# Second global attention: head groups summed in one compact result, and another order of the bank-7 products

### What is the reference?

```python
def _L2_attn_ref(x, Wqkv, bqkv, Wout, bout):
    n_heads = 16
    B, L, D = x.shape
    head_dim = D // n_heads
    qkv = (x @ Wqkv + bqkv).reshape(B, L, 3, n_heads, head_dim)
    q, k, v = (qkv[:, :, 0], qkv[:, :, 1], qkv[:, :, 2])
    scores = jnp.einsum('bqhd,bkhd->bhqk', q, k) / math.sqrt(head_dim)
    pos = jnp.arange(L)
    bias = -jnp.abs(pos[None, :] - pos[:, None]).astype(jnp.float32)
    slopes = jnp.asarray(_alibi_slopes(n_heads))
    scores = scores + slopes[None, :, None, None] * bias[None, None]
    probs = jax.nn.softmax(scores, axis=-1)
    out = jnp.einsum('bhqk,bkhd->bqhd', probs, v).reshape(B, L, D)
    return out @ Wout + bout
```

### Which lines change?

The values v are stored with a stride of 136 instead of 128 for each head group, so that the 32 columns that a head's product reads have its 8 features at 8 times the group's number, and zeros elsewhere. The value products of the 4 head groups then add up in the same accumulation in bank 6, each group filling its own 8 rows in 32. The full 128-row result is copied to SBUF once for each sequence, and the output projection is one product for each tile of 128 tokens, with its weights reordered on the way in. v is written by two additions instead of one. On TensorE the three bank-7 products of steps 1, 3 and 5 move from the end of the step to behind the scores, with the same waits but one; on ScalarE the copy of the transposed input moves ahead of the copies of the transposed probabilities.

```diff
-        wo, bo, bv = sb("a2_wo", [P, G, D]), sb("a2_bo", [P, D]), sb("a2_bv", [P, D])
+        wo, bo, bv = sb("a2_wo", [P, D]), sb("a2_bo", [P, D]), sb("a2_bv", [P, D])
...
-        v = sb("a2_v", [P, 2, TPS, HEADS, R])
+        v = sb("a2_v", [P, 2, TPS, G * (P + HD)])
...
-        attT = sb("a2_attT", [P, 2, G, LEN])
+        attT = sb("a2_attT", [P, 2, LEN])
...
                         mm.then_inc(scored, 1)
+                    if s == 1 and seq(1):
...
+                            mm = pe.transpose(bank[7][:, t * P:(t + 1) * P], stage[:, t, :], core.ident[:])
+                        mm.then_inc(turned, 1)
+                    if s == 3 and seq(1):
...
+                            mm = pe.matmul(bank[7][:, t * D:(t + 1) * D], xT[:, slot, t * P:(t + 1) * P], wv[:], start=True, stop=True)
+                        mm.then_inc(v_made, 1)
+                    if s == 5 and seq(-1):
+                        b, slot = sequence(b0, k, -1), (k // 8 - 1) % 2
+                        pe.wait_ge(attT_ready, b + 1)
+                        if has(-1):
+                            pe.wait_ge(qk_ready, b0 * G + ((k + 1) // 2 + 1))
+                        for t in range(TPS):
+                            mm = pe.matmul(bank[7][:, t * D:(t + 1) * D], attT[:, slot, t * P:(t + 1) * P], wo[:], start=True, stop=True)
+                        mm.then_inc(out_made, 1)
                     if has(3):
...
-                        if reused(4, 2):
-                            pe.wait_ge(attT_ready, b0 * G + (k - 4) // 2)
+                        if g == 0 and seq(-1 if k % 8 >= 4 else -2):
+                            pe.wait_ge(attT_ready, sequence(b0, k - 4, 0))
                         for j in range(TPS):
                             for c in range(G):
-                                mm = pe.matmul(bank[6][c * R:(c + 1) * R, 0:LEN], v[:, slot, j, G * g + c, :],
-                                               probT[:, (k - 5 + c // 2) % 4, c % 2, j, :], start=j == 0, stop=j == TPS - 1)
+                                mm = pe.matmul(bank[6][c * R:(c + 1) * R, 0:LEN], v[:, slot, j, g * P + c * R:g * P + (c + 1) * R],
+                                               probT[:, (k - 5 + c // 2) % 4, c % 2, j, :], start=g == 0 and j == 0,
+                                               stop=g == G - 1 and j == TPS - 1)
                         mm.then_inc(attended, 1)
-                    if s == 1 and seq(1):
...
-                    if s == 3 and seq(1):
...
-                    if s == 5 and seq(-1):
...
-                        pe.wait_ge(attT_ready, G * b + G)
...
-                            for g in range(G):
-                                mm = pe.matmul(bank[7][:, t * D:(t + 1) * D], attT[:, slot, g, t * P:(t + 1) * P], wo[:, g, :],
-                                               start=g == 0, stop=g == G - 1)
-                        mm.then_inc(out_made, 1)
...
-                        nc.vector.tensor_tensor(v[:, slot, :, :, 0:HD], bank[7][:, 0:LEN].rearrange("p (t h f) -> p t h f", t=TPS, f=HD),
-                                                bv[:, None, :].rearrange("p a (h f) -> p a h f", f=HD).to_broadcast([P, TPS, HEADS, HD]),
-                                                ALU.add).then_inc(v_ready, 1)
+                        for t in range(TPS):
+                            spread = v[:, slot, t, :].rearrange("p (g n) -> p g n", g=G)[:, :, 0:P]
+                            made = nc.vector.tensor_tensor(spread.rearrange("p g (c r) -> p g c r", c=G)[:, :, :, 0:HD],
+                                                           bank[7][:, t * D:(t + 1) * D].rearrange("p (g c f) -> p g c f", g=G, c=G),
+                                                           bv[:].rearrange("p (g c f) -> p g c f", g=G, c=G), ALU.add)
+                        made.then_inc(v_ready, 1)
...
                         e.then_inc(expd, 1)
+                    if s == 1 and seq(1):
...
+                        nc.scalar.copy(xT[:, slot, :], bank[7][:, 0:LEN]).then_inc(xT_ready, 1)
                     if has(3):
...
-                    if has(4) and k % 2 == 1:
-                        g, slot = (k - 4) % 8 // 2, (k - 4) // 8 % 2
+                    if has(4) and (k - 4) % 8 == 7:
+                        slot = (k - 4) // 8 % 2
...
-                        nc.scalar.copy(attT[:, slot, g, :], bank[6][:, 0:LEN]).then_inc(attT_ready, 1)
-                    if s == 1 and seq(1):
...
-                        nc.scalar.copy(xT[:, slot, :], bank[7][:, 0:LEN]).then_inc(xT_ready, 1)
+                        nc.scalar.copy(attT[:, slot, :], bank[6][:, 0:LEN]).then_inc(attT_ready, 1)
...
-    arrays["L2_wo"] = heads_apart(inputs["L2_attn_Wout"].T).transpose(2, 1, 0)
+    arrays["L2_wo"] = inputs["L2_attn_Wout"].T.reshape(D, 4, 4, 8).transpose(2, 1, 3, 0).reshape(P, D)
```

More of the change, by code:

```diff
@@ L1136, in step @@
                         mm.then_inc(scored, 1)
[L1137 to L1147, removed]
-                    if has(4) and k % 2 == 1:
-                        u, g, slot = pair(b0, k, 4), (k - 4) % 8 // 2, (k - 4) // 8 % 2
-                        pe.wait_ge(probT_ready, u + 1)
-                        if reused(4, 2):
-                            pe.wait_ge(attT_ready, b0 * G + (k - 4) // 2)
-                        for j in range(TPS):
-                            for c in range(G):
-                                mm = pe.matmul(bank[6][c * R:(c + 1) * R, 0:LEN], v[:, slot, j, G * g + c, :],
-                                               probT[:, (k - 5 + c // 2) % 4, c % 2, j, :], start=j == 0, stop=j == TPS - 1)
-                        mm.then_inc(attended, 1)
                     if s == 1 and seq(1):
@@ L1180, in step @@
                         for t in range(TPS):
-                            for g in range(G):
-                                mm = pe.matmul(bank[7][:, t * D:(t + 1) * D], attT[:, slot, g, t * P:(t + 1) * P], wo[:, g, :],
-                                               start=g == 0, stop=g == G - 1)
+                            mm = pe.matmul(bank[7][:, t * D:(t + 1) * D], attT[:, slot, t * P:(t + 1) * P], wo[:], start=True, stop=True)
                         mm.then_inc(out_made, 1)
+                    if has(3):
+                        u, a = pair(b0, k, 3), (k - 3) % 2
+                        pe.wait_ge(prob_ready, u + 1)
+                        if reused(3, 1):
+                            pe.wait_ge(probT_ready, u)
+                        for h in range(2):
+                            for j in range(TPS):
+                                for t in range(TPS):
+                                    mm = pe.transpose(bank[4 + h][:, j * LEN + t * P:j * LEN + (t + 1) * P],
+                                                      prob_n[:, a, h, t, j * P:(j + 1) * P], core.ident[:])
+                        mm.then_inc(flipped, 1)
+                    if has(4) and k % 2 == 1:
+                        u, g, slot = pair(b0, k, 4), (k - 4) % 8 // 2, (k - 4) // 8 % 2
+                        pe.wait_ge(probT_ready, u + 1)
+                        if g == 0 and seq(-1 if k % 8 >= 4 else -2):
+                            pe.wait_ge(attT_ready, sequence(b0, k - 4, 0))
+                        for j in range(TPS):
+                            for c in range(G):
+                                mm = pe.matmul(bank[6][c * R:(c + 1) * R, 0:LEN], v[:, slot, j, g * P + c * R:g * P + (c + 1) * R],
+                                               probT[:, (k - 5 + c // 2) % 4, c % 2, j, :], start=g == 0 and j == 0,
+                                               stop=g == G - 1 and j == TPS - 1)
+                        mm.then_inc(attended, 1)
                 in_line(pe, step)
@@ L1273, in step @@
                         e.then_inc(expd, 1)
+                    if s == 1 and seq(1):
+                        b, slot = sequence(b0, k, 1), (k // 8 + 1) % 2
+                        act.wait_ge(turned, b + 1)
+                        if seq(-1):
+                            act.wait_ge(qk_made, G * (b - 1))
+                        nc.scalar.copy(xT[:, slot, :], bank[7][:, 0:LEN]).then_inc(xT_ready, 1)
                     if has(3):
```

### Where does the old version spend its time?

The page is one execution under the profiler, slowest core; times in us unless marked ns, Lnnn a source line. Parts: engine busy times, 40 slices in busy tenths (PEclk is TensorE's granted clock), DMA queues, the critical chain, the costliest instruction groups (busy, mean ns, idle before and its releaser), DMA issues. The chain is left out here.

```text
span 6354.2 us, 216931 instructions
## 1 busy us (share of the span) xinstructions
PE 5636.0 (89%) x81715; PEld 4619.0 (73%) x81736; DVE 4406.7 (69%) x10812; ACT 3388.2 (53%) x9489; POOL 2576.8 (41%) x2581
## 2 busy tenths in 40 slices
PE   5855589978998999899989998999999959898988
PEld 2243456657887888788878877887788758898988
DVE  6648466668886888688868886887788753333333
ACT  2624246655664666466646665665566524444444
POOL 0000034436773777377737763775477500000000
PEclk9975789999998999899989999999999988898989
DMA  0000000002221222122212221222122200000000
GB/s 14 1 8 3 14 1 1 1 5 79 65 65 42 65 65 66 42 65 66 66 43 65 65 59 49 66 66 67 42 65 65 58 18 1 15 0 15 0 15 13
DMA packets 258354, 241.77 MB, mean 38 GB/s; under 512 B 57536, under 2 KB 251600, under 8 KB 254688
## 3 DMA queue, kind: packets, MB, share of 16 engines
q1 hardware_dynamic: 257632, 230.97, 13.6%
HBM read 39.92 MB, written 2.10 MB: 7 GB/s over the span
## 5 line engine op out<-in xcount | busy, mean ns | idle before, releaser
L1684 POOL TENSOR_TENSOR w_rope<-w_by_cos,w_by_sin 128x512 f32<-128x512 f32 x768 | 976.4, 1271 | 70.5 <-DVE w_by_sin L1616 70.5
L1678 POOL TENSOR_TENSOR w_unit<-w_rope,w_inv_norm 128x512 f32<-128x512 f32 x768 | 800.8, 1043 | 277.6 <-issue 228.6
L1512 PE MATMUL banks<-w_w,w_xT 128*128 128x256 f32 x3072 | 798.2, 383 | 14.2 <-DVE w_by_sin L1616 14.2
L1730 ACT COPY w_v<-banks 128x256 f32<-128x256 f32 x768 | 285.8, 372 | 971.3 <-PE banks L1591 971.3
L1615 DVE TENSOR_TENSOR w_by_cos<-banks,w_cos 128x512 f32<-128x512 f32 x768 | 531.0, 691 | 271.9 <-ACT w_square L1701 266.2
L1668 POOL TENSOR_TENSOR w_prob_n<-w_prob,w_inv_total 128x256 f32<-128x256 f32 x768 | 480.3, 625 | 532.5 <-DVE w_inv_total L1651 523.5
L2206 ACT ACTIVATE m_hid<-banks,m_bias 128x256 f32<-128x256 f32 x1024 | 429.1, 470 | 383.1 <-PE banks L2173 376.6
L1512 PEld LDWEIGHTS banks<-w_w,w_xT 128*128 128x128 f32 x3072 | 527.7, 192 | 60.4 <-DVE w_by_sin L1616 19.8
L2236 DVE SCALAR_TENSOR_TENSOR x<-banks,m_comb,x 128x128 f32 (+1 forms) x512 | 156.0, 346 | 586.0 <-PE banks L2183 586.0
L1591 PE MATMUL banks<-w_w,w_xT 128*128 128x128 f32 x3072 | 549.1, 302 | 7.8 <-ACT w_xT L1692 5.0
L1581 PEld LDWEIGHTS banks<-w_probT,w_v_win 64*64 64x64 f32 x24576 | 430.9, 135 | 129.1 <-issue 129.0
(11 more groups left out here) (432 smaller groups left out, 11566.0 us busy)
## 6 DMA issues: line engine op xcount, KB each, us to landing
w_v_win<-w_v SPq DMA_DIRECT2D x2688, 64.0 KB, 2.0
w_v_win<-w_v SPq DMA_DIRECT2D x384, 32.0 KB, 1.9
w_w<-in_r_w SPq DMA_DIRECT2D x7, 1536.0 KB, 6.4
m_w<-in_m_w SPq DMA_DIRECT2D x8, 1024.0 KB, 5.8
w_wo<-in_r_wo SPq DMA_DIRECT2D x7, 1024.0 KB, 8.1
g_w<-in_g_w SPq DMA_DIRECT2D x6, 384.0 KB, 3.1
out_x<-x SPq DMA_DIRECT2D x1, 2048.0 KB, 8.7
g_w<-in_g_w SPq DMA_DIRECT2D x6, 192.0 KB, 3.0
```

Of the source, the lines that this page charges most:

```text
L1512: mm = pe.matmul(bank[a][:, t * 2 * P:(t + 1) * 2 * P], xT[:, slot, t * P:(t + 1) * P], w[:, hp, 0:2 * P], start=True, stop=True)
L1678: nc.gpsimd.tensor_tensor(unit[:, a].rearrange("p (g f) -> p g f", f=HD2), rope[:, a].rearrange("p (g f) -> p g f", f=HD2), inv_norm[:, a, ...
L1684: nc.gpsimd.tensor_tensor(rope[:, a], by_cos[:, a], by_sin[:, a], ALU.add).then_inc(roped, 1)
```

### What were the times without the change?

| what | value |
|---|---|
| median of 3 runs | 6350.7 us (6348.31 to 6354.74) |
| time of the profiled execution | 6356.03 us |
| span of its trace | 6354.2 us |
| TensorE busy over the span (PE) | 5636.0 us, 89% |
| VectorE busy (DVE) | 4406.7 us, 69% |
| ScalarE busy (ACT) | 3388.2 us, 53% |
| GpSimd busy (POOL) | 2576.8 us, 41% |
| mean granted TensorE clock | 0.933 |

### Faster or slower?

The kernel now needs 0.68% less time.

The kernel after takes 6307.9 us (median of 4 runs, 6304.5 to 6310.7) against 6350.2 us before: ratio 0.9932, 95% interval 0.9915 to 0.9949, that is 32 to 54 us less. The time went from the third attention. From TensorE's first query and key product to the copy of the stream with which the next layer begins, it took 607.7 us before (815.1 to 1422.8 us) and 557.9 us after (813.7 to 1371.6 us): 49.8 us less. The layers behind it, which are unchanged, took 4931.4 us to the end of the span before and 4935.8 us after.

What follows compares the result with a forecast made beforehand. TensorE was taken to set the pace, busy 94.79 of 100 us in the changed stretch. Output products 24.6 plus waits 27.9 minus 4 kept back made 48.5 us less, about 6302 us, 8 times in 10 between 6291 and 6318 us.

Steps and rivals of the forecast that it cites:

- three waits: TensorE, ahead of the query and key product: xT copy, v addition and one unnamed; all 27.9 us removed by the order.
- Fewer output products: Output projection on TensorE: three of four head-group products go, three quarters of 32.8 us busy time, 24.6 us.
- Two of three waits gone: TensorE's waits for the xT copy, 8.8 us, and without a named releaser, 9.4 us: covered by transposes and value products.
- the wait of 9.4 us without a named releaser: TensorE, ahead of the query and key product: by its place behind the output products, the addition into x; removed.
- The third wait: TensorE's wait for the addition that makes v: 9.7 us, removed because 2.13 us of work covers VectorE's maximum and addition.
- The allowance of 4 us for waits that come back: TensorE in the changed stretch: 4 us kept for waits returning at the edges or where an engine arrives late.
- The way to a slower kernel: Bank-7 products too early, each standing about 1.3 us: 62 us against 52.5 won, 6360 us; slower by over 0.2%: 0.02.

### Why was the prediction right, and where its terms were off?

The forecast was 6302 us, with 6291 to 6318 us as range; 6307.9 us were measured. TensorE was named as what sets the pace of the third attention, and the forecast was 48.5 us less: 24.6 us of output products and 27.9 us of three waits, with 4 us kept back for waits that come again. In the traces the third attention (the stage, from its first query and key product to the copy of the stream at the next layer) lost 49.8 us, from 607.7 to 557.9 us; the median of the kernel fell by 42.3 us.

**The main cause** is that TensorE, which was busy for 94.8 of 100 us there, has less to do and stands less: it now stands for 2.25 instead of 5.21 us in 100. At full clock a sequence takes 32.64 us instead of 35.69 us. The order alone (bank-7 products directly behind the scores) gives 1.78 us of that, the compact result alone (one output product for each tile instead of four) 1.28 us; measured apart, the two add up to the whole.

**Fewer output products: right in kind, sized too high.** Three quarters of the line's 32.8 us busy time, 24.6 us, were to fall away. In the order of the kernel before, the 16 instructions of a sequence took 2.05 us, and with the compact result the 4 that are left took 0.71 us, so 1.34 us in a sequence went, 16 x 1.34 = 21.4 us. That is 0.11 us for each instruction taken away, so about 0.26 us of the group stay whatever their number (worked out from these two lengths), and a quarter of the products takes more than a quarter of the busy time.

**Two of three waits gone: right.** Behind each bank-7 product there now stand transposes and, in these odd steps, value products, about 2 us of work, in which the engine that reads the result can be done. The wait for the copy of the transposed input fell from 8.8 to 0.6 us, and the wait of 9.4 us without a named releaser to nothing. That the latter belonged to the addition into the stream was read from its place, and rightly: in the trace of the kernel before, that addition ended at 1029.08 us and the product that waits for it in the code began at 1029.19 us. With the compact result alone the wait stayed at 9.4 us, with the order alone it went, so it hangs on the place of the output product and not on its length.

**The third wait: wrong.** The wait for the v addition (9.7 us) was to go the same way, since VectorE can do its maximum of 1.22 us and the addition within the 2.1 us. It stayed at 10.4 us. The step that failed is the assumption that the addition waits only for the v product: it also waits until the value products have read the old v in the same buffer, two sequences back, and their last one stood at the end of the very same step. In the step that was read, VectorE was ready at 1031.28 us and stood 1.25 us for it. So the transposes and value products behind the v product could not cover the addition. With the value products ahead of the transposes in this one step, and nothing else changed, the wait fell from 10.4 to 1.5 us, a sequence from 32.64 to 31.81 us and the kernel's median from 6307.9 to 6294.4 us. The allowance of 4 us for waits that come back was too small for this one.

**A term that was not in the sum: the tails.** A product that is followed at once costs less than its row's length: the output product of the kernel after is 0.66 us long, and the next group begins 0.50 us behind its start. Before, the output product was followed by a wait and took 2.05 us and then 0.69 us of waiting; with the order alone the next group began 1.84 us behind its start. That is 0.21 us beside the wait, and with the transposed input (0.44 us plus 0.55 us of waiting before, 0.22 us after) 0.22 us more: about 0.43 us in a sequence, 6 to 7 us in all. This is what the Trainium skill says in "TensorE: Matmul & The Clock Gate", section "Step-by-step: what each phase is for": the end of one product runs on while the next one starts, so an isolated product costs more than one in a stream. The traces here agree, with the 0.21 and 0.22 us.

**A term that belongs to neither part: the clock.** At the stage's begin the granted clock is 0.50, which is 1.2 of 2.4 GHz, after about 36 us in which TensorE had done nothing. It rose 32.2 us behind the first query and key product before and 24.3 us after; 7.9 us less at half clock are worth about 3 us (an estimate: with the compact result in the old order the clock rose 8.0 us earlier than before, and the way to the first output product was 3.3 us shorter). In that run the old order stood and the clock rose 24.2 us behind the first product, so the earlier rise doesn't need the new order; that it fell to the kernel after is luck as far as is known.

In sum: 21.4 us of products, 17.6 us of waits (8.2 + 9.4), 6 to 7 us of tails and about 3 us of clock make 48 to 49 us, and the stage lost 49.8 us. The forecast came near in part by luck: the wait that stayed and the products that were sized too high, 13 us together, were made up by two terms that it didn't have and by the 4 us that it kept back. The kernel's median fell by less than the stage. In the traced executions the layers ahead of the stage took 1.4 us less and the unchanged layers behind it 4.4 us more; these varied between 4931.4 and 4935.8 us over the five kernels that were run, and which layer that comes from was not followed up. The other 4.5 us come from which executions were traced: that of the kernel before was 5.8 us above its median, that of the kernel after 1.3 us.

The way to a slower kernel that was named, the three bank-7 products coming so early that each stands about 1.3 us for its input or for the bank, didn't come about: apart from the first and the last of the stage, none of the three stood in the new place.

### What carries over to other kernels?

To hide a hand-over, look for everything that the reader waits for, not only the result that is handed over: a double buffer whose old half is still read in the same step ties the writer to that last reader, and no work behind the product can cover it. Work on the engine that sets the pace is worth its start-to-start time, not its row's length: take a group away by what its remaining part costs, and count the tail that a product in front of a wait leaves uncovered. Where two parts of a change act on one engine at different places, running each alone shows quickly whether their gains add up; here they did, to 0.01 us in a sequence (1.78 and 1.28 us alone, 3.05 us together).

### What did the runs show of the hardware that was not expected?

The moment at which TensorE's granted clock rises from 0.50 to 1.00 moved from 6.6 to 32.2 us behind the stage's first query and key product over five kernels, one traced execution of each: before, after, the new order alone, the compact result alone, and the kernel after with the value products first in one step. In the last (6.6 us) and the kernel after (24.3 us) TensorE does the same in this stage up to 6.6 us behind that product, where the clock rose in the last; the first score product, for instance, begins 4.86 us behind the first query and key product in both. Here are two windows of the last (length; busy us and instructions of PE, PEld, DVE, ACT and POOL; granted clock, DMA share, GB/s):

```profile
820.00:825.00 5.00, 5.00 (x25) 2.56 (x24) 1.22 (x2) 0.00 (x0) 0.00 (x0) 0.66 0.00 0
825.00:830.00 5.00, 3.99 (x30) 2.45 (x30) 4.33 (x7) 3.40 (x9) 0.97 (x1) 1.00 0.02 3
```

And two of the kernel after, in which TensorE is just as busy and stays at half clock:

```profile
820.00:825.00 5.00, 5.00 (x27) 2.46 (x25) 1.73 (x3) 1.57 (x4) 0.00 (x0) 0.50 0.00 0
830.00:835.00 5.00, 5.00 (x26) 2.60 (x25) 2.53 (x3) 1.57 (x4) 1.16 (x2) 0.50 0.00 0
```

The 17.7 us between the two went with 6.8 us in the way to the first output product (55.1 against 61.9 us), less than half of them: at full clock TensorE soon stood for the other engines there (3.99 us busy in the second window). So some 7 us can go into or out of an execution of this stage without the change of the kernel being their cause, as far as these two traces show. That is a sixth of the 42.3 us that the change was worth, and a reason to compare such changes by the time of a sequence at full clock. What sets the moment stays open.
